# Perceiver layer with top-2 experts: half of the context turned by VectorE in 32x32 blocks, and 16 early expert tiles

### What does this kernel compute?

```python
x = x + cross_attention(layernorm(x), ctx, ctx)    # one head of 256; x [64,32,256], ctx [64,257,256]
x = x + self_attention(layernorm(x))               # 16 heads of 16, rope, causal, with output projection
h = layernorm(x)                                   # feeds gate, experts and residual
gates = softmax(h @ gate_W)                        # 8 experts
tk_g, tk_i = top_k(gates, 2); tk_g = tk_g / (sum(tk_g) + 1e-8)
out = h                                            # cw: tk_g at the two chosen experts, 0 elsewhere
for e in range(8):
    hid = relu(h @ W1[e] + b1[e])                  # 256 -> 512
    out = out + cw[:, e:e+1] * (hid @ W2[e] + b2[e])
return x + out
```

### What was edited?

Two of the four batches of each group (batches 2 and 3) are loaded a second time into a new tile `ctx_cut`, in quarters of 64 features: quarter q of all 256 keys lies on partitions 32q to 32q+31, eight keys on each. One VectorE transpose of 32x32 blocks per batch writes `ctxT` from it. `ctx_in` is still loaded whole. TensorE transposes, and ScalarE copies, only batches 0 and 1. So that a feature's place on the partitions is the same for both ways, chunk c of the features is now every second feature (`chunk`), in the fused query weights too.

Self-attention's values move to the bank `gp`, with the gate's small results moved to its start; every engine's order within a slot is changed, on TensorE so that `self_values`, `cross_mix` and `self_scores`, made of small tiles, follow each other. The number of early tiles, and with it the tiles per loop body, goes from 12 to 16; the first 10 use one output bank, the others alternate between two. Several semaphores are merged. The dummy products at the start go from 8 to 10, and 12 more are added.

```diff
+QUARTERS = 4
+BLOCK = P // QUARTERS
+CUT = 2
+CUT_KEYS = SK * QUARTERS
-LOOK = 12
+LOOK = 16
+APART = 10
...
+        ctx_cut = sb("ctx_cut", [P, 2, CUT, CUT_KEYS, D // QUARTERS])
...
-            return turn[1] if isinstance(t.i, int) and t.index() < EARLY else exp_bank[t.pair]
+            return turn[1] if isinstance(t.i, int) and t.index() < APART else exp_bank[t.pair]
...
+        def chunk(ap, c):
+            return ap.rearrange("p (m c) -> p c m", c=DC)[:, c]
...
+            def load_cut(g):
+                src = ctx[bass.ds(g.index() * GB, GB)][GB - CUT:GB, 0:S - 1]
+                w = D // QUARTERS
+                for n in range(CUT):
+                    for q in range(QUARTERS):
+                        sp.dma_start(ctx_cut[q * BLOCK:(q + 1) * BLOCK, g.p, n].unsqueeze(1),
+                                     src[n:n + 1, :, q * w:(q + 1) * w].rearrange("b (k n) e -> k b n e", n=CUT_KEYS)).then_inc(cut_loaded[g.p], 16)
...
                 load_x(g)
                 load_context(g)
+                load_cut(g)
...
+            def blocks_turned(g, b):
+                dve.wait_ge(cut_loaded[g.p], g.visits() * (16 * CUT * QUARTERS))
+                if not (isinstance(g.i, int) and g.index() < 2):
+                    dve.wait_ge(s["scores"], g.count(2))
+                n = b - (GB - CUT)
+                nc.vector.transpose(ctxT[:, g.p, b, :, 0:S - 1].rearrange("p c (s k m) -> p m s c k", s=SK, m=QUARTERS),
+                                    ctx_cut[:, g.p, n].rearrange("p (m s) (e c) -> p m s c e", s=SK, c=DC)).then_inc(s["cut_ready"], 1)
...
-                wait(pe, s["ctxT_ready"], g.count(1) * 5 + (0, 0, 2, 1)[b])
+                wait(pe, s["ctxT_ready"], g.count(1) * (GB - CUT + 1))
                 for c in range(DC):
                     for k in range(SK):
-                        last = nc.tensor.transpose(turn[(b + 1) // 2 % 2][:, (c * SK + k) * P:(c * SK + k + 1) * P],
-                                                   ctx_in[:, g.p, b, k, c * P:(c + 1) * P], ident)
+                        last = nc.tensor.transpose(turn[b % 2][:, (c * SK + k) * P:(c * SK + k + 1) * P],
+                                                   chunk(ctx_in[:, g.p, b, k], c), ident)
...
-            for b in range(GB):
+            keep_busy(12)
+            for b in range(GB - CUT):
                 turn_context(Group(0, 0), b)
...
             def self_values(b):
-                wait_apart(pe, s["att_sub_ready"], b.count(), pe_passed)
+                wait(pe, s["gate_exp_ready"], b.count(2))
+                pe.wait_ge(s["xn2T_ready"], b.count())
+                wait_apart(pe, s["v_heads_ready"], b.count(1), pe_passed)
...
             def norm3T(c):
                 wait(pe, s["places_ready"], c.count(1))
+                pe.wait_ge(s["v_heads_ready"], values_by(c, 1))
                 pe.wait_ge(s["xn3_ready"], c.count())
...
             def slot(a, b, d, c, f):
-                run((norm1T, a), (self_weightsT, d), (norm3T, c), (queries, a), (self_mix, d), (turn0, f), (cross_scores, a), (norm2T, b),
-                    (turn1, f), (logits_rows, c), (self_keys, b), (cross_probsT, a), (self_queries, b), (cross_mix, a), (self_yT, d),
-                    (self_scores, b), (cross_mixT, a), (turn2, f), (self_out, d), (turn3, f), (self_values, b), (cross_out, a), (ranks, c))
+                run((norm1T, a), (norm3T, c), (self_weightsT, d), (queries, a), (self_mix, d), (logits_rows, c), (norm2T, b),
+                    (cross_scores, a), (self_queries, b), (self_yT, d), (self_keys, b), (self_out, d), (cross_probsT, a), (self_values, b),
+                    (cross_mix, a), (self_scores, b), (cross_mixT, a), (turn1, f), (turn0, f), (ranks, c), (cross_out, a))
...
+                elif t.index() < APART:
+                    pe.wait_ge(s["exp_out_ready"], t.count(1))
+                elif t.index() < APART + 2:
+                    pe.wait_ge(s["x2_ready"], G)
+                    pe.wait_ge(s["places_ready"], G)
                 else:
-                    pe.wait_ge(s["exp_out_ready"], t.count(1))
+                    pe.wait_ge(s["exp_out_ready"], t.count(2))
```

The VectorE order of a slot, after the change:

```diff
+                run((logits_largest, c), (self_sums, d), (norm1, f), (self_scaled, d), (cross_largest, a), (mean1, f), (gate_sum_of, c),
+                    (blocks3, f), (gates_of, c), (cross_bias, a), (queries_of, b), (largest_gates, c), (keys_second, b),
+                    (largest_experts, c), (self_end, d), (weights_sum, c), (keys_first, b), (normed1, f), (norm3, d), (chosen_rows, c),
+                    (cross_mix, a), (routed_rows, c), (mean3, d), (cross_sum, a), (routed_sum, c), (self_largest, b), (less_largest, b),
+                    (gate_places, c), (normed3, d), (cross_end, a), (norm2, a), (mean2, a), (bias_score, f), (blocks2, f), (normed2, a),
+                    (slot_rows, c), (own_places, c), (bias_score_end, f), (own_slots, c))
```

More of the change, by code:

```diff
@@ L377, in perceiver_layer @@
         rows_stored = [sem("rows_stored0"), sem("rows_stored1")]
-        slots_empty, spare_stored, gate_in, w1_in, w2_in, exp_b_in, tri_ready = (
-            sem(n) for n in ("slots_empty", "spare_stored", "gate_in", "w1_in", "w2_in", "exp_b_in", "tri_ready"))
+        slots_empty, spare_stored, w1_in, w2_in = (
+            sem(n) for n in ("slots_empty", "spare_stored", "w1_in", "w2_in"))
         scattered = [sem("scattered0"), sem("scattered1")]
@@ L534, in _ @@
             pool.wait_ge(consts_in, 16)
[L535 to L538, removed]
+            nc.gpsimd.tensor_copy(earlier[:], cst[:, C_EARLIER:C_EARLIER + P]).then_inc(constants_set, 1)
+            nc.gpsimd.tensor_copy(causal_low[:], cst[:, C_CAUSAL:C_CAUSAL + T]).then_inc(constants_set, 1)
+            nc.gpsimd.tensor_copy(query_rows[:], cst[:, C_QUERY:C_QUERY + P]).then_inc(constants_set, 1)
+            pool.wait_ge(rows_in, 64)
             residual1(Group(0, 0))
@@ L610, in scatter_out @@
                     in_=exp_scaled[:, t.pair], in_offset=None).then_inc(scattered_out[t.pair], 16)
[L612 to L619, removed]
+            run((gather, early(0)), (gather, early(1)), (gather, early(2)), (gather, early(3)), (gather, early(4)), (rstd2, group(15)),
+                (residual3, group(12)), (gather, early(5)), (rstd3, group(13)), (scatter_out, early(0)), (gather, early(6)),
+                (residual2, group(14)), (residual3, group(13)), (scatter_out, early(1)), (gather, early(7)), (gather, early(8)),
+                (rstd3, group(14)), (residual3, group(14)), (residual2, group(15)), (scatter_out, early(2)), (scatter_out, early(3)),
+                (gather, early(9)), (gather, early(10)), (scatter_out, early(4)), (gather, early(11)), (scatter, group(12)),
+                (rstd3, group(15)), (gather, early(12)), (scatter_out, early(5)), (gather, early(13)), (scatter_out, early(6)),
+                (scatter, group(13)), (residual3, group(15)), (gather, early(14)), (scatter, group(14)), (scatter_out, early(7)),
+                (gather, early(15)), (scatter_out, early(8)), (scatter, group(15)), (scatter_out, early(9)), (scatter_out, early(10)),
+                (scatter_out, early(11)), (gather, early(16)), (gather, early(17)), (scatter_out, early(12)), (scatter_out, early(13)),
+                (scatter_out, early(14)), (scatter_out, early(15)), (gather, early(18)), (gather, early(19)))
@@ L683, in values @@
                     last = nc.scalar.copy(v_heads[rows, :, :, r, 0:DH].rearrange("p b c w -> p (b c) w"),
-                                          sa[1][rows, D:2 * D].rearrange("p (n w) -> p n w", w=DH))
+                                          gp[rows, D:2 * D].rearrange("p (n w) -> p n w", w=DH))
                 last.then_inc(s["v_heads_ready"], 1)
@@ L758, in expert_xT @@
                 nc.scalar.copy(xgT[:, t.pair], turn_bank(t)[:, 0:D].rearrange("p (c t) -> p c t", c=DC)).then_inc(s["xgT_ready"], 1)
[L760 to L769, removed]
-                (relu, early(6)), (current_w1, early(9)), (expert_xT, early(10)), (relu, early(7)), (current_w1, early(10)),
-                (expert_xT, early(11)), (current_w1, early(11)), (current_w1, early(12)), (relu, early(8)), (expert_xT, early(12)),
-                (relu, early(9)), (relu, early(10)), (relu, early(11)), (current_w1, early(13)), (expert_xT, early(13)))
@@ new lines, in _ @@
+            run((norm1T, group(15)), (norm3T, group(12)), (self_weightsT, group(13)), (queries, group(15)), (gates_exp, group(12)),
+                (norm2T, group(14)), (cross_exp, group(15)), (cross_probsT, group(15)), (self_yT, group(13)), (current_w1, early(0)),
+                (cross_mixT, group(15)), (values, group(14)), (current_w1, early(1)), (expert_xT, early(0)), (expert_xT, early(1)),
+                (self_exp, group(14)), (relu, early(0)), (current_w1, early(2)), (expert_xT, early(2)), (norm2T, group(15)),
```

(93 more changed lines are left out.)

155 lines of the change are left out of this document (47 added, 108 removed).

### What did one profiled run look like?

How to read it: one execution, slowest core, us unless ns; L and a number is a source line. 1 busy time by engine, 2 the same in 40 slices (tenths; PEclk the granted TensorE clock), 3 DMA queues, 4 the chain that set the end, 5 groups by cost and what they waited for, 6 DMA issues and landing times.

```text
span 449.2 us, 13439 instructions
## 1 busy us (share of the span) xinstructions
PE 396.3 (88%) x4800; PEld 329.9 (73%) x4800; DVE 247.5 (55%) x922; ACT 215.6 (48%) x488; POOL 180.6 (40%) x266
## 2 busy tenths in 40 slices
PE   6878999999999999999998999976599999999800
PEld 5756777778787787877866888864489999999700
DVE  0234567777787677877788457632323333333445
ACT  1243566556565566655654465431345555555200
POOL 1112123545435453454533548631545555554300
PEclk9588999999999999999999999998989999999955
DMA  7943564445645475444622212110122222222179
GB/s 230 257 96 91 171 178 128 109 138 184 155 141 88 159 187 139 144 115 139 189 75 69 63 48 73 38 50 25 47 60 70 73 73 72 71 72 72 35 255 318
DMA packets 49501, 52.76 MB, mean 117 GB/s; under 512 B 16800, under 2 KB 36576, under 8 KB 49440
## 3 DMA queue, kind: packets, MB, share of 16 engines
q1 hardware_dynamic: 42512, 39.78, 31.2%
q0 software_dynamic: 4768, 10.28, 7.4%
q10 hardware_dynamic: 2176, 2.10, 1.4%
HBM read 42.65 MB, written 9.76 MB: 117 GB/s over the span
## 4 chain that ended last, share of the span: by engine, by line
PE 69%; DMA 14%; DVE 5%; issue 5%; ACT 2%; SPq 1%; POOL 1%; ACTq 1%; DVEq 0%; POOLq 0%
PE xa L1389 13%; PE turn L1178 6%; DMA ctx_in<-in_ctx 6%; PE sa L1208 6%; PE sa L1440 5%; PE gp L1440 5%; PE turn L1416 4%; PE xa L1281 4%; PE sa L1153 3%; PE xa L1208 3%; PE xa L1293 3%; PE sa L1250 2%; DMA w<-choice_rows 2%; PE sa L1355 2%; PE xa L1153 2%
## 5 line engine op out<-in xcount | busy, mean ns | idle before, releaser
L1389 PE MATMUL xa<-ctxT,ctx_in 128*128 128x128 f32 x624 | 78.3, 277 | 1.3 <-ACT ctxT L758 1.2
L1389 PEld LDWEIGHTS xa<-ctxT,ctx_in 128*128 128x128 f32 x624 | 76.7, 193 | 3.6 <-issue 1.0
L608 POOL DMA_INDIRECT choice_rows<-exp_scaled,ids x39 | 38.2, 979 | 62.5 <-DVE exp_scaled L1102 60.4
L645 ACT COPY ctxT<-turn 128x512 f32<-128x512 f32 x64 | 37.4, 589 | 26.8 <-PE turn L1178 26.8
L597 POOL DMA_INDIRECT ctxT<-normed_rows,ids x39 | 37.9, 972 | 23.6 <-DMA ids<-slots 13.3
L524 POOL TENSOR_TENSOR var_eps<-mean_var,eps 128x1 f32<-128x1 f32 x48 | 9.6, 201 | 91.4 <-DVE mean_var L787 89.6
L752 ACT COPY ctx_in<-w 128x1024 f32 x39 | 40.6, 1045 | 10.8 <-issue 7.3
L1087 DVE TENSOR_TENSOR ctxT<-xa,b_cols 128x512 f32<-128x512 f32 x39 | 27.0, 691 | 33.1 <-PE xa L1389 26.0
L1178 PE MATMUL turn<-cst,ctx_in 128*128 128x128 f32 x256 | 41.6, 292 | 2.7 <-DMA ctx_in<-in_ctx 2.0
L758 ACT COPY ctxT<-turn 128x256 f32<-128x256 f32 x39 | 14.5, 372 | 50.1 <-PE turn L1153 45.3
L1178 PEld LDWEIGHTS turn<-cst,ctx_in 128*128 128x128 f32 x256 | 32.1, 150 | 6.9 <-issue 1.9
(11 more groups left out here) (165 smaller groups left out, 809.1 us busy)
## 6 DMA issues: line engine op xcount, KB each, us to landing
ctx_in<-in_ctx SPq DMA_DIRECT2D x16, 1024.0 KB, 6.0
w<-in_W SPq DMA_DIRECT2D x16, 512.0 KB, 5.0
x_in<-in_x SPq DMA_DIRECT2D x16, 128.0 KB, 2.6
ctx_last<-in_ctx SPq DMA_DIRECT2D x16, 128.0 KB
normed_rows<-xn SPq DMA_DIRECT2D x16, 128.0 KB, 1.7
w<-choice_rows ACTq DMA_DIRECT2D x8, 256.0 KB, 7.8
w<-choice_rows SPq DMA_DIRECT2D x8, 256.0 KB, 7.2
out<-x SPq DMA_DIRECT2D x8, 256.0 KB, 6.3
```

The source lines that it names most:

```text
L608: nc.gpsimd.indirect_dma_start(out=choice_rows, out_offset=bass.IndirectOffsetOnAxis(ap=ids[:, t.slot, 2:3], axis=0), in_=exp_scaled[:, t. ...
L645: nc.scalar.copy(ctxT[:, g.p, b, :, 0:S - 1], turn[(b + 1) // 2 % 2][:].rearrange("p (c k) -> p c k", c=DC)).then_inc(s["ctxT_ready"], 1)
L1389: last = mm(xa[t.pair][:, m * P:(m + 1) * P], w1_now[:, t.pair, k, m * P:(m + 1) * P], xgT[:, t.pair, k], start=(k == 0), stop=(k == DC - 1))
```

### How fast was the old version?

| what | value |
|---|---|
| time, median of 3 runs | 448.98 us (447.56 to 450.82) |
| the profiled execution's own time | 451.01 us |
| its span | 449.2 us |
| TensorE (PE) busy | 396.3 us (88%) |
| VectorE (DVE) busy | 247.5 us (55%) |
| ScalarE (ACT) busy | 215.6 us (48%) |
| GpSimd (POOL) busy | 180.6 us (40%) |
| chain that ended last, by engine | PE 69%, DMA 14%, DVE 5%, issue 5% |
| DMA | 49501 packets, 52.76 MB, mean 117 GB/s |

### What was expected?

The prediction took TensorE to set the pace of the groups, at 13.3 us each. It summed 449 - 13 (transposes) - 6 (early tiles, banks) + 4 (longer first loads) = 434 us, range 421 to 449.

### What happened to the run time?

New time over old: 1.074, so slower.

The kernel became slower: 484.73 us as the median of 4 runs (478.33 to 486.31) against 448.27 us (444.92 to 450.82). The ratio is 1.074, with a 95% interval from 1.066 to 1.083. The profiled execution took 486.27 us, with a span of 484.4 us; it and one other run, the two longest, are not in the ratio.

The account below looks back on a forecast made before the run.

Parts of the forecast that it names:

- about 11.3 of a new slot of 12.1: VectorE's work per group: 9.9 us plus 1.2 to 1.5 us for two block transposes, called close in a 12.1 us slot.
- The saving on TensorE: Half the context transposes leave TensorE, 1.23 us per group; 0.85 us expected to be realised, 13 us over some 15 groups.
- The opposite case: Cut loads at 53 ns per packet make the DMA queue set the pace, 13.7 us per group, about 456 us; slower by over 1%: 0.10.
- the good case: Cut-load packets at an estimated 30 ns add 3.8 us to 6.9 us of DMA busy time per group, which fits.
- the longer start: Before the first group, two cut copies stand ahead of constants and weights: plus 4 us.
- the early tiles and the two banks: Four more early tiles and two output banks fill much of TensorE's idle 8.5 + 3.2 us from 280 to 360 us: 6 us less.

### Why was the prediction wrong?

The forecast was 434 us, with 421 to 449 as the range, and 0.80 for faster. The kernel took 484.73 us. By parts:

**Where the time went.** The main cause of the loss is a loop through the new loads. The loads of the cut context for group g+2 are issued only when `mix` of group g is made. VectorE's block transpose of that group stands early in the next slot, ahead of the bias that the current group's softmax needs. So each `mix` (0.5 us) waits for a load that the `mix` before it released: about 1.3 us until x and context are issued, 6 us for eight issues, 2.3 to 11.5 us for the landing of the last one, 1.1 us for the block transpose, and some 4.5 us from the bias through exponential, transposes and product to the next `mix`. With the eight loads issued ahead of the wait for `mix`, same packets, same orders on the other engines, the kernel took 439.06 us, 0.981 of the kernel before. With only VectorE's block transpose moved behind the bias it took 452.5 us. Slots fell from 16.85 us to 13.79 and 14.44 us. Both hold an extra wait of TensorE for the whole context. A kernel with that wait alone took 472.51 us, so some 33 and 20 us belong to the loop; the 12 us from there to the change are within the noise of the two ratios.

**The step that failed** is the sentence that VectorE's work would make "about 11.3 of a new slot of 12.1. That is close, with an order that must not stall", and the 13 us credited on it. It added up busy times. The order that could stall was on the page of the diff: block transpose before bias, load behind `mix`. Following that path once, with the 6.0 us that a 1 MB load of context already took to land, would have shown a load on the way from one `mix` to the next. That time was on the page of the kernel before (KB each, median us to landing):

```profile
ctx_in<-in_ctx SPq DMA_DIRECT2D x16, 1024.0 KB, 6.0
```

Measured: VectorE waited 45.2 us for the cut context in the whole run, and the slots took 40.0 us more instead of 13 us less.

**The saving on TensorE was over-read, too.** With the loop gone, a slot took 13.79 us against 14.18, so 5.8 us in 15 slots, not 13. Two sizes were off. The slot was taken as 13.3 us from 48 transposes in 40 us; first to last `mix` says 14.18. A block transpose was taken as 0.6 to 0.75 us from another operation of 128x512; it took 1.115 us, so 2.2 us per group are added to VectorE, which then works 36.95 of 40 us. TensorE's own busy time fell from 14.0 us per slot (39.40 of 40 us, slot of 14.18) to 13.1 to 13.3 us (38.09 and 38.60 of 40 us, slot of 13.79), less than the 1.23 us counted, and it was idle for more of each slot. Why no more than 0.39 us per slot came back was not tested; VectorE's load and the DMA share of 0.87 to 0.93 are both candidates. The Trainium skill (VectorE: DVE Perf Modes, The three transpose paths) gives 311 ns for a 128x128 transpose on VectorE, in 32x32 blocks and bfloat16; an estimate from it for the four of a 128x512 operation, 1.24 us, is nearer to the measured 1.115 us than the neighbour's row was, although the type differs.

**The opposite case had the right symptom and the wrong cause.** It said that small packets might cost 53 ns each and fill the DMA engines, with VectorE waiting for cut pieces, at 456 us. VectorE did wait for them, 14 times in 16 groups. But the added packets cost (0.449 x 16 x 484.4 - 0.312 x 16 x 449.2) / 34816 = 36 ns each, and by the same working 30 ns with the loads issued early (0.471 x 16 x 438.0 in place of the first term). That is near the 30 ns put on them in the good case, for which the forecast had no row. The mean DMA share was 0.67, so the engines were not full throughout: with the same packets issued earlier they worked at a share of 0.87 to 0.93, and the kernel was faster than before. They were full in bursts, though. During a long landing (139.73 to 148.89 us) the share in the 2 us stretches from 140 to 148 us was 0.66 to 1.32, and from 150 to 152 us, when VectorE and TensorE worked again, it was 0.03. Small packets counted because their time lay inside the loop, with nothing else to do. Beside the extra wait, large packets alone gave 454.04 us, two issues alone 454.01 us, both together 443.9 us. (In these three kernels the cut tile holds other values than it should; they serve for their times only.)

**Issue time was left out of the sum.** A cut load took SyncE 0.607 us in the median, and eight about 6 us per group, on the path from `mix` to `mix`. SyncE's queue, 1% of the chain before, held 23% of it after. The Trainium skill (DMA: Bandwidth & Descriptors, Issuing engines are not separate DMA queues) calls the time that a sequencer takes to initiate a DMA "usually small relative to the DMA itself". For one cut load this trace agrees, 0.607 us of issue before at least 2.3 us to landing. For eight in a row it doesn't: 6 us of issue stood before a last landing of 2.3 to 2.8 us in the shortest turns.

**The other terms held.** For the longer start 4 us were forecast, and the first `mix` came 2.6 us later (4.0 with the loads moved). For the early tiles and the two banks 6 us less were forecast; last `mix` to the end took 7.4 us less, and 9.4 us less with the loads moved. No run changed the start or the early tiles alone, so the sizes agree and the causes are not shown.

**What stays open.** The change and the kernel with only the extra wait lie 12 us apart, and their intervals overlap. The one has landings of 9.2 to 11.5 us in three slots, every second one between 93 and 195 us, and the other none above about 6 us. The DMA engines were busy through them; neither why they are so long nor why they come in one of the two was tested.

### What carries over to other kernels?

A double-buffered load isn't prefetched if its issue waits for the step just before the one it feeds. Before moving work to an engine with room, follow one loop through the orders of all engines, from the wait that releases the load to the same wait one slot later, and add issue times and landing to it; if the loop is longer than the busiest engine's slot, it sets the pace. Where a new buffer is free earlier than the ones it is loaded with, give its load a release of its own: that, with one more wait of TensorE, turned a loss of 7% into a gain of 2% here. And read the DMA share in stretches shorter than a slot: a mean of 0.67 held bursts at 1.3 on the path and gaps at 0.03.

### What did the runs show of the hardware?

- A DMA issue isn't of one price: a 64 KB load in 256 B packets took 0.607 us to issue (median), with 2 KB packets 0.420 us. A load of 256 KB took 0.455 us in 256 B packets and 0.395 us in 2 KB packets.
- Two loads of 256 KB behind 1 MB of context landed 6.1 to 6.8 us after the last issue, eight of 64 KB with the same bytes 2.3 us after theirs at best. Part of the wait had moved from issue to landing, so counting either alone misleads.
- TensorE's idle time cost it the clock as well: 0.91 of full speed from 120 to 160 us in the change, with TensorE busy for 29.93 of 40 us, against 1.00 with the loads early. After TensorE had executed nothing from 144 to 148 us the granted clock was 0.50 (1.2 instead of 2.4 GHz) from 148 to 152 us. From bias to `mix` that turn took 5.0 us (150.00 to 155.01), the next one, at full clock, 4.4 us (166.15 to 170.58).
